# Attention and feed-forward kernel: the value piece of a slot moved between the scores and the second transpositions

**Profiler page.** How to read it: one execution, slowest core, us unless ns; L and a number is a source line. 1 busy time by engine, 2 the same in 40 slices (tenths; PEclk the granted TensorE clock), 3 DMA queues, 4 the chain that set the end, 5 groups by cost and what they waited for, 6 DMA issues and landing times.

```text
span 262.4 us, 6455 instructions
## 1 busy us (share of the span) xinstructions
PE 246.4 (94%) x2480; PEld 181.4 (69%) x2480; DVE 195.1 (74%) x472; ACT 193.1 (74%) x479; POOL 177.2 (68%) x217
## 2 busy tenths in 40 slices
PE   7678999999999998999999998999999999899973
PEld 3456666676667786778767875777766876677863
DVE  2868878878887868777887668777787678878345
ACT  3577888888887777886788777888688667886520
POOL 1849896889656556887677565955478646855962
PEclk9999999999999999999999999999999999999998
DMA  6950000000000000000000000000000000000000
GB/s 183 261 156 2 2 2 0 2 0 4 0 2 2 2 2 0 2 0 2 2 0 22 0 2 2 2 0 2 2 0 2 21 2 0 1 4 2 2 20 20
DMA packets 5582, 4.87 MB, mean 19 GB/s; under 512 B 496, under 2 KB 4592, under 8 KB 5552
## 3 DMA queue, kind: packets, MB, share of 16 engines
q1 hardware_dynamic: 5440, 4.26, 6.0%
q10 hardware_dynamic: 112, 0.20, 0.3%
HBM read 3.93 MB, written 0.52 MB: 17 GB/s over the span
## 4 chain that ended last, share of the span: by engine, by line
PE 75%; DVE 10%; ACT 8%; issue 2%; DMA 2%; POOL 1%; POOLq 0%; DVEq 0%
PE pv_bank L726 20%; PE score_bank L701 16%; PE ptr_lo L713 11%; ACT probs L381 5%; PE ptr_hi L732 5%; DVE negmax L515 3%; PE ptr_hi L713 3%; PE ptr_hi L747 2%; PE proj_bank L662 2%; PE proj_bank L663 2%; DMA x_sb<-in_x 2%; PE proj_bank L664 2%; PE ptr_lo L662 2%; PE pv_bank L662 2%; PE pv_bank L663 2%
## 5 line engine op out<-in xcount | busy, mean ns | idle before, releaser
L247 POOL TENSOR_TENSOR probs<-probs,rden 128x512 f32<-128x512 f32 x128 | 130.8, 1041 | 68.9 <-DVE rden L520 68.5
L381 ACT ACTIVATE probs<-score_bank,negmax 128x512 f32<-128x512 f32 x128 | 87.8, 688 | 17.5 <-DVE negmax L515 17.3
L515 DVE TENSOR_REDUCE negmax<-score_bank 128x1 f32<-128x512 f32 x128 | 81.9, 681 | 0.7
L726 PE MATMUL pv_bank<-probsT,values 128*64 128x256 f32 x496 | 60.4, 385 | 0.0
L524 DVE COPY probsT<-ptr_hi 128x512 f32<-128x512 f32 x63 | 43.5, 691 | 15.7 <-PE ptr_hi L713 13.9
L713 PEld LDWEIGHTS ptr_lo<-ident,probs 64*128 64x128 f32 x504 | 37.2, 138 | 25.1 <-DVE q_lo L505 11.3
L713 PE MATMUL ptr_lo<-ident,probs 64*128 64x64 f32 x504 | 43.1, 226 | 5.8 <-ACT tT L397 2.3
L726 PEld LDWEIGHTS pv_bank<-probsT,values 128*64 128x64 f32 x496 | 32.8, 136 | 15.6
L713 PE MATMUL ptr_hi<-ident,probs 64*128 64x64 f32 x504 | 43.5, 226 | 0.0
L387 ACT ACTIVATE probsT<-ptr_lo 128x512 f32<-128x512 f32 x63 | 37.7, 599 | 3.4 <-PE ptr_lo L713 2.8
L713 PEld LDWEIGHTS ptr_hi<-ident,probs 64*128 64x128 f32 x504 | 37.1, 138 | 0.0
(11 more groups left out here) (178 smaller groups left out, 376.8 us busy)
## 6 DMA issues: line engine op xcount, KB each, us to landing
ctx_sb<-in_ctxT SPq DMA_DIRECT2D x1, 576.0 KB, 8.2
wq_sb<-in_Wq SPq DMA_DIRECT2D x2, 256.0 KB, 5.6
wo_sb<-in_Wo SPq DMA_DIRECT2D x1, 512.0 KB, 8.7
w_sb<-in_w SPq DMA_DIRECT2D x2, 256.0 KB, 7.1
wk_sb<-in_Wk SPq DMA_DIRECT2D x2, 192.0 KB, 5.5
wv_sb<-in_Wv SPq DMA_DIRECT2D x2, 192.0 KB, 5.6
x_sb<-in_x SPq DMA_DIRECT2D x1, 384.0 KB, 6.7
out<-out_sb SPq DMA_DIRECT2D x3, 128.0 KB, 2.1
```

The costliest lines, as they stand in the source:

```text
L247: nc.gpsimd.tensor_tensor(probs[:, u % 2, i, :], probs[:, u % 2, i, :], rden[:, u % 2, i:i + 1].to_broadcast([P, NK]), ALU.mult).then_inc( ...
L381: nc.scalar.activation(probs[:, u % 2, i, :], score_bank[i][:, :], ACT.Exp, bias=negmax[:, u % 2, i:i + 1], accum_out=den[:, u % 2, i:i + ...
L515: nc.vector.tensor_reduce(negmax[:, u % 2, i:i + 1], score_bank[i][:, :], AX_X, ALU.max, negate=True).then_inc(maxed, 1)
L726: ins = nc.tensor.matmul(pv_bank[cols(h, DH), 0:NQ], values[:, kt, c:c + DH], probsT[:, u % 2, h, kt, :], start=(kt == 0), stop=(kt == KT ...
```

**Timings so far.**

- median of 3 runs: 264.3 us (263.74 to 265.69)
- profiled execution: its own time, span: 264.19 us, 262.4 us
- TensorE matmul busy: 246.4 us, 94% of the span
- VectorE, ScalarE, GpSimd busy: 195.1, 193.1, 177.2 us
- share of the chain that ended last: PE, DVE, ACT: 75%, 10%, 8%
- copies of value pieces from pv_bank, ScalarE L377: 29 of 606 ns
- mean granted clock: 0.997

**Task.**

```python
q = layernorm(x) @ Wq; k = context @ Wk; v = context @ Wv      # 16 heads of 64
attn = softmax(q @ k.T * 64 ** -0.5)                           # per head, 256 x 512
x = x + (attn @ v) @ Wo + bo
h = relu(layernorm(x) @ w1[0] + b1[0])                         # expert 0 alone counts
t = layernorm(x)
x = x + layernorm_affine(t + h @ w2[0] + b2[0])                # gamma, beta
```

**Change tried.** The value piece of a slot stands between the scores and the second transpositions instead of at the end of the slot. ScalarE copies it in the same slot, behind the first exponential. The pieces run in slots 1 to 28 instead of 0 to 27, and the product with the values waits for one piece more.

```diff
         def pieces_before(u):
 
-            return 4 + min(u, UNITS - 4)
+            return 4 + min(max(u - 1, 0), UNITS - 4)
 
         def has_piece(u):
-            return u < UNITS - 4
+            return 0 < u <= UNITS - 4
 
         def piece_of(u):
 
-            b, p = divmod(u, PAIRS)
+            b, p = divmod(u - 1, PAIRS)
...
@@ ScalarE
-                if u > 0 and has_piece(u - 1):
-                    _, half, kt = piece_of(u - 1)
-                    keep_values(pieces_before(u - 1), half, kt)
                 if not more:
                     keep_attn(u - 1)
                 keep_transposed(u, 0)
...
                 if more:
                     exp_tile(u + 1, 0)
+                if has_piece(u):
+                    _, half, kt = piece_of(u)
+                    keep_values(pieces_before(u), half, kt)
                 keep_transposed(u, 1, ptr_lo if more else score_bank[2])
@@ TensorE
                 transpose_probs(u, 0)
                 scores(u + 1)
+
+                if has_piece(u):
+                    vb, half, kt = piece_of(u)
+                    if u == 1:
+                        pe.wait_ge(wv_rest, 2)
+                        pe.wait_ge(v_kept, 4)
+                    else:
+                        pe.wait_ge(attn_kept, u - 1)
+                    if half == 0:
+                        pe.wait_ge(ctx_rest, 2 * vb)
+                    value_piece(vb, half, kt, pv_bank)
                 pe.wait_ge(lo_kept, 2 * u + 1)
                 pe.wait_ge(hi_kept, 2 * u + 1)
                 transpose_probs(u, 1)
                 if u > 0:
 
                     pe.wait_ge(attn_kept, u - 1)
-                    pe.wait_ge(v_kept, pieces_before(u))
+                    pe.wait_ge(v_kept, pieces_before(u + 1))
...
-                if has_piece(u):
-                    vb, half, kt = piece_of(u)
-                    if u == 0:
-                        pe.wait_ge(wv_rest, 2)
-                        pe.wait_ge(v_kept, 4)
-                    else:
-                        pe.wait_ge(attn_kept, u)
-                    if half == 0:
-                        pe.wait_ge(ctx_rest, 2 * vb)
-                    value_piece(vb, half, kt, pv_bank)
```

**Outcome.** Change in run time: +9.5%.

The changed kernel takes 288.8 us (288.66 to 291.51) where the kernel before takes 264.1 us in the same rounds: a ratio of 1.0945, 95% interval 1.0902 to 1.0988, so 24.8 us slower. The forecast was 277 us, with a range up to 282 us.

A forecast was written before the change was run, and what follows sets the result against it. TensorE was taken to set the pace in a plain slot. 0.5 us more in each of 27 slots, 13.5 us, less 0.7 us for slot 0, gave 264.3 + 12.8 = 277 us, range 269 to 282 us.

The forecast's parts named there:

- That the kernel becomes slower, since the old place covers the way from the query projection to q_lo: At a slot's end, the piece covers a latency; removing 0.78 us gives back only about 0.3 us; slower by over 1%: 0.89.
- That a plain slot grows by about 0.5 us: In a plain slot, the product starts 0.83 us later, minus 0.3 us given back at the end: about 0.5 us more.
- That every slot grows as the plain one does: Slots with feed-forward work have the same order of exponential and copy, so 0.5 us in 27 slots, 13.5 us.
- That 0.7 us is gained in slot 0, the first, which loses its piece: Slot 0 has no piece after the change, so 0.7 us is taken off the total.
- That the product waits for the copy behind the exponential: In mid-slot, ScalarE's copy follows the first exponential and ends about 3.55 us in; the product can start at about 3.7 us.
- That the piece costs 0.78 us wherever it stands: The piece with its gap takes 0.78 us; by TensorE's order alone the product starts at most 2.87 + 0.78 = 3.65 us in.
- That the kernel could end not slower, if the idle time ahead of the second transpositions took the piece in and the exponential came earlier: Strongest counter-case: product starts at about 3.1 us, with 0.3 us given back, 264 us; chance within 1% 0.07, faster 0.04.
- That only the place and the waits matter, and not the pieces being a slot later: Over the whole kernel, the work done stays the same; only its place and its waits differ; no size given.

**Why the prediction was right in direction and too small.**

The main cause: at the end of a slot the value piece (three matmuls) filled time in which TensorE would mostly have waited anyway, above all for q_lo, the rest of the queries that VectorE takes from the bank in which the next transpositions are to be written. In the middle of the slot it pushes back the second transpositions and the product with the values. Without any of the 28 pieces the kernel takes 264.2 us, as long as with them at the end of their slots (264.1 us); with them in the middle it takes 288.8 us.

**That the kernel becomes slower, since the old place covers the way from the query projection to q_lo.** Right, in direction and reason. With the piece gone from the end, TensorE's idle time ahead of the first transpositions that q_lo ends grew from 0.9 us to 12.0 us between 20 and 255 us of the traces. With the pieces left out altogether GpSimd's scaled probabilities held TensorE too, 12 times and for 4.8 us, which the prediction did not have.

**That a plain slot grows by about 0.5 us.** Right for seven slots: 6.69 us became 7.23 us. The product starts 3.79 us into the slot (forecast: 3.7 us), and the end gives back 0.38 us (forecast: 0.3 us). TensorE went on 0.06 us after the end of q_lo; the 0.15 us assumed for this came from no row.

**That every slot grows as the plain one does.** This is the step that failed. It took 0.5 us for 27 slots, those with feed-forward work too, since the order of exponential and copy is the same in them. The order is the same, but the idle time that a slot had to spare was different at both ends:
- The product started 2.87 us into a plain slot, of which some 0.25 us was idle time ahead of the second transpositions, where TensorE waited for the probabilities that GpSimd scales. It started 2.58 us into a slot with feed-forward work, which had no such wait. Both now have it at 3.79 us: 0.92 us later in one, 1.21 us in the other.
- The end gives back 0.38 us in a plain slot and nothing in most slots with feed-forward work. There ScalarE does an exponential and the hidden layer's activations ahead of q_hi, so that in slot 13 of the kernel before, with the piece still at the end, q_lo ended 7.25 us into the slot and the next one began at 7.31 us. The part of that slot behind the product's start took 4.73 us before and after, with TensorE busy for 4.73 and then 4.06 us.

The ten slots with feed-forward work grew by 1.04 to 1.22 us, 11.7 us in all (in the three that transpose t the end gave back 0.07 to 0.16 us). Eleven others grew by 0.83 to 0.94 us, 9.8 us in all: three with transposed x, whose product moved by 0.91 us and whose end gave nothing back, and eight whose product moved by 1.20 us and whose end gave back 0.27 to 0.37 us. Only seven grew by 0.48 to 0.64 us, 3.8 us in all. So 25.3 us stand against the 13.5 us of the forecast. Its 27 slots were also one too few: pieces stand in 28, and slot 28, which gained a piece and lost none, grew by 1.20 us.

**That 0.7 us is gained in slot 0, the first, which loses its piece.** Wrong: it took 5.90 us before and 6.06 us after. q_lo ended 5.84 us into it before, so nothing could be gained there either.

**That the product waits for the copy behind the exponential.** Right in part. The product does wait for the copy. But with the full piece the copy waits for the piece, not for the exponential: in the plain slot it starts 0.03 us behind the end of the piece's last matmul, when ScalarE had been free for 0.07 us. The copy's own 0.60 us then hold the product about 0.2 us longer than the transpositions do. A copy of half the columns removed that in the trace (4.5 us over 28 slots), though the rounds fell only by 0.9 us, to 288.0 us. With the piece cut to one matmul the exponential became the limit, and the product started at 3.61 us; the kernel took 283.9 us. That the product's start came so near the forecast (3.79 and 3.7 us) is partly luck: the two limits, the exponential and the piece, happen to lie close together.

The product has to wait for the whole copy although it writes 256 of the bank's 512 columns. The Trainium skill bears on why this wait can't be dropped, in "PSUM — Partial Sum Buffer", section "PSUM bank collisions raise a hardware error": two engines must not be in one bank and quadrant of partitions (32 of them) at the same time, even at different columns. No run here tried it.

**That the piece costs 0.78 us wherever it stands.** Too small. Between the scores and the second transpositions it adds 0.99 us in a slot that had no idle time there (1.99 us became 2.98 us from the first to the second transpositions), and 0.75 us in a plain slot, where the 0.25 us of idle time took in the rest. Over the 28 slots that stretch grew by 25.3 us, the way from there to the product by 5.4 us, and 5.5 us came back behind it.

**That the kernel could end not slower, if the idle time ahead of the second transpositions took the piece in and the exponential came earlier.** Neither held. That idle time was 0.25 us, and in only ten of the 28 slots, and the exponential starts 2.24 us into a plain slot instead of 2.22 us, as it still waits for its row maximum.

**That only the place and the waits matter, and not the pieces being a slot later.** The runs bear this out for the slots 2 to 27. With the pieces a slot later but at the old place the kernel took 266.2 us, and in its trace those slots kept their lengths within 0.02 us. Slot 28 gained 1.8 us, from a wait for a shared bank that the changed kernel doesn't have, and the first two slots 2.5 us, at a lower granted clock (0.78) in that execution.

**What to carry to other kernels.**

Before work on an in-order engine is moved, ask what it covers where it stands: if the next instruction waits for a result that comes later anyway, the work is free there, and moving it away gives nothing back. Read this in each kind of slot and not in one: here the plain slot alone gave 0.5 us, and the 21 others gave 0.8 to 1.2 us. A kernel with the work left out tells what the work costs at its place: here, for 28 pieces, no more than 1 to 2 us.

**What the runs showed of the hardware.**

A change between matmuls in 64-row pairs and matmuls over the full height came with idle time of its own. The weight loads of the changed kernel in slot 13, one with feed-forward work, ahead of the piece and of the second transpositions:

```profile
121.12 0.19 PEld L662 LDWEIGHTS pv_bank<-wv_hi,ctx_hi 96*128 96x128 f32 x1 [0.37 <-issue]
...
122.02 0.13 PEld L713 LDWEIGHTS ptr_lo<-ident,probs 64*128 64x128 f32 x1 [0.36 <-issue]
```

In the kernel before, loads behind the scores, the query projection and the key projection: of the second transpositions, of the key projection, and of the piece.

```profile
112.07 0.14 PEld L713 LDWEIGHTS ptr_lo<-ident,probs 64*128 64x128 f32 x1
...
115.96 0.19 PEld L662 LDWEIGHTS proj_bank<-ctx_hi,wk_hi 96*128 96x128 f32 x1
...
116.55 0.19 PEld L662 LDWEIGHTS pv_bank<-wv_hi,ctx_hi 96*128 96x128 f32 x1
```

Behind a projection of its own shape (96 rows) the piece's weights are loaded with no idle time, while the matmul at 116.54 runs. From the 128 rows of the query projection to the 96 of the key projection there is none either, nor from the scores to the transpositions, both in pairs of 64 rows. But from the scores' pairs to the piece the load starts 0.32 us after the last pair of scores (120.80), with 0.37 us idle ahead of it, and another 0.36 us stand ahead of the 64-row transpositions behind the piece. The piece's three matmuls and the gap behind them take 0.90 us there instead of the 0.78 us at the end of a plain slot, and 0.1 us more is lost ahead of them. The Trainium skill, "TensorE: Matmul & The Clock Gate", section "The mechanism", has the matmuls keep their order while a weight load may run ahead of them if its row groups are free or it goes to the background buffer. In the three rows above the load ran ahead though the matmuls in front of it held its rows too, so by that rule it went to the background buffer; the row groups do not tell these loads from the two that waited. No run here shows why those two did not run ahead.
